# A fused transformer block: another layout for the first norm's factors in DRAM, and other instruction orders on four engines

**Trace summary.** How to read it: one execution, slowest core, us unless ns; L and a number is a source line. 1 busy time by engine, 2 the same in 40 slices (tenths; PEclk the granted TensorE clock), 3 DMA queues, 4 the chain that set the end, 5 groups by cost and what they waited for, 6 DMA issues and landing times.

```text
span 1063.4 us, 24070 instructions
## 1 busy us (share of the span) xinstructions
PE 935.2 (88%) x8988; PEld 797.0 (75%) x8988; DVE 668.0 (63%) x1082; ACT 555.2 (52%) x1255; POOL 458.6 (43%) x394
## 2 busy tenths in 40 slices
PE   5668898979979799797998989989898998979898
PEld 4457686868868588686877878878687886868787
DVE  3737586574865648566575866657476575757743
ACT  4536455544555456454565555556455555644542
POOL 4345335353443434434353443535344353532533
PEclk9769998998989999898999999999899999989999
DMA  4210011011100001101011110101011011100000
GB/s 172 81 30 21 31 38 34 2 40 30 39 30 16 25 28 39 30 20 30 20 40 30 39 30 20 30 20 40 30 39 30 1 39 30 40 10 1 21 21 20
DMA packets 31354, 34.05 MB, mean 32 GB/s; under 512 B 9056, under 2 KB 26656, under 8 KB 31200
## 3 DMA queue, kind: packets, MB, share of 16 engines
q1 hardware_dynamic: 31104, 33.59, 10.2%
q10 hardware_dynamic: 224, 0.10, 0.0%
HBM read 25.27 MB, written 8.42 MB: 32 GB/s over the span
## 4 chain that ended last, share of the span: by engine, by line
PE 68%; issue 14%; ACT 6%; POOL 5%; DVE 3%; DMA 2%; ACTq 1%; POOLq 0%; DVEq 0%; SPq 0%
PE ps L1080 6%; PE ps L1219 6%; PE ps L1081 6%; PE ps L1082 6%; PE ps L1220 5%; PE ps L1225 5%; PE ps L1235 4%; PE ps L1238 4%; PE ps L1236 4%; PE ps L1191 4%; PE ps L1108 3%; PE ps L1181 3%; PE ps L1206 3%; PE ps L1109 3%; PE ps L1111 3%
## 5 line engine op out<-in xcount | busy, mean ns | idle before, releaser
L285 POOL TENSOR_TENSOR h_lo<-h,h_hi 128x512 fp32r<-128x512 f32 x128 | 164.0, 1286 | 165.6 <-ACT h_hi L512 161.7
L291 POOL TENSOR_TENSOR probs<-probs,recip 128x512 f32<-128x512 f32 x128 | 140.2, 1095 | 214.3 <-DVE recip L823 157.8
L834 DVE SCALAR_TENSOR_TENSOR shared<-shared,ps 128x512 f32<-128x512 f32 x128 | 87.6, 685 | 161.0 <-ACT shared L507 159.9
L1080 PE MATMUL ps<-out_w_hi,h_hi 128*128 128x256 f32 x512 | 149.8, 293 | 6.2 <-issue 5.6
L1081 PE MATMUL ps<-out_w_lo,h_hi 128*128 128x256 f32 x512 | 148.1, 289 | 3.2 <-issue 3.2
L1082 PE MATMUL ps<-out_w_hi,h_lo 128*128 128x256 f32 x512 | 147.4, 288 | 0.0
L512 ACT CAST h_hi<-h 128x512 fp32r<-128x512 f32 x128 | 79.1, 618 | 92.9 <-DVE h L841 92.0
L507 ACT ACTIVATE shared<-ps 128x512 f32<-128x512 f32 x128 | 76.4, 597 | 94.5 <-PE ps L1225 91.7
L1219 PE MATMUL ps<-xn_hi,gate_w_hi 128*128 128x512 f32 x256 | 116.2, 454 | 2.6 <-DVE shared L834 1.2
L1220 PE MATMUL ps<-xn_hi,gate_w_lo 128*128 128x512 f32 x256 | 106.4, 416 | 5.0 <-issue 5.0
L1081 PEld LDWEIGHTS ps<-out_w_lo,h_hi 128*128 128x128 f32 x512 | 100.7, 197 | 11.1 <-issue 9.2
(11 more groups left out here) (92 smaller groups left out, 2048.9 us busy)
## 6 DMA issues: line engine op xcount, KB each, us to landing
x_in<-in_x SPq DMA_DIRECT2D x16, 512.0 KB, 3.4
xT_in<-in_xT SPq DMA_DIRECT2D x16, 512.0 KB, 3.3
out<-result SPq DMA_DIRECT2D x15, 512.0 KB, 3.0
inv_all<-inv_rows SPq DMA_DIRECT2D x15, 256.0 KB, 5.0
shared<-in_attT SPq DMA_DIRECT2D x1, 1024.0 KB, 7.6
shared<-in_gateT SPq DMA_DIRECT2D x1, 1024.0 KB, 9.5
shared<-in_hidT SPq DMA_DIRECT2D x1, 1024.0 KB, 4.9
shared<-in_outT SPq DMA_DIRECT2D x1, 1024.0 KB, 5.7
```

The costliest lines, as they stand in the source:

```text
L285: nc.gpsimd.tensor_tensor(h_lo[:, j % KEPT, :], h[:, j % 2, :], h_hi[:, j % KEPT, :].bitcast(F32), ALU.subtract).then_inc(h_lo_done, 1)
L291: nc.gpsimd.tensor_tensor(own, own, recip[:, p % TOGETHER, :].unsqueeze(2).to_broadcast([P, SEQS, L]), ALU.mult).then_inc(divided, 1)
L834: nc.vector.scalar_tensor_tensor(act_g[:, :], act_g[:, :], 1.0, ps[:, GATE, :], ALU.add, ALU.mult).then_inc(silu_done, 1)
L1080: nc.tensor.matmul(dst, a_hi, b_hi, start=first, stop=False, skip_group_check=skip)
```

**Timings so far.**

| what | value |
|---|---|
| median of 3 runs | 1056.92 us (1055.09 to 1058.74) |
| the profiled execution's own time | 1065.48 us |
| its span in the profile | 1063.4 us |
| mean granted TensorE clock | 0.947 of full |
| PE busy | 935.2 us (88%) |
| DVE busy | 668.0 us (63%) |
| ACT busy | 555.2 us (52%) |
| POOL busy | 458.6 us (43%) |

**Reference program.**

```python
# x (128, 64, 256), t = cond_256 (128, 64); 16 heads of 16; HIDDEN = 1024
def _tc_rmsnorm(x, t, gw, gb, bw, bb):
    g = (t @ gw.T + gb)[:, None, :]
    b = (t @ bw.T + bb)[:, None, :]
    inv_rms = rsqrt(mean(x * x, axis=-1, keepdims=True) + EPS)
    return g * x * inv_rms + b
def _attention(x, Wq, Wk, Wv, Wo):      # softmax(q k^T / 4) v, then Wo
...
def _swiglu(x, gate_w, hid_w, out_w):
    return silu(x @ gate_w.T) * (x @ hid_w.T) @ out_w.T
x1 = x + _attention(_tc_rmsnorm(x, t, g1w, g1b, b1w, b1b), Wq, Wk, Wv, Wo)
out = x + x1 + _swiglu(_tc_rmsnorm(x1, t, g2w, g2b, b2w, b2b), gate_w, hid_w, out_w)
```

**Patch.**

- inv1_rows gets the shape 128 x 4, so each partition's 4 factors are written as one run of 16 bytes instead of 4 single values of 4 bytes. The read back copies the same 2 KB to every partition, now with token order p*4 + k.
- scale_rows reads inv1_all with a stride of 4 values, in a four-dimensional view, and writes xn1 in the old token order. It still makes one DVE instruction of 1024 values per partition.
- row_maxima also waits for the shift that last used its slice of row_max.
- The calls in the lists of POOL, ACT, DVE and PE have a new order in all the tile functions. No call is added or dropped. Some of the moves in the steady tile are shown.

```diff
-        inv1_rows = nc.dram_tensor("inv1_rows", (BLK, P), F32, kind="Internal").ap()
+        inv1_rows = nc.dram_tensor("inv1_rows", (P, BLK), F32, kind="Internal").ap()
...
                     sp.wait_ge(inv1_done, t + 2)
-                    sp.dma_start(inv1_rows.rearrange("k p -> p k"), inv1[:, :],
-                                 allow_slow_non_contiguous=True).then_inc(inv1_out, 16)
+                    sp.dma_start(inv1_rows, inv1[:, :]).then_inc(inv1_out, 16)
                     sp.wait_ge(inv1_out, 16 * t + 16)
-                    sp.dma_start(inv1_all[:, :], inv1_rows.rearrange("k p -> (k p)").unsqueeze(0).to_broadcast([P, TOK])
+                    sp.dma_start(inv1_all[:, :], inv1_rows.rearrange("p k -> (p k)").unsqueeze(0).to_broadcast([P, TOK])
                                  ).then_inc(inv1_in, 16)
...
@@ POOL, steady_tile
                 divide(t, 2)
+                next_inverse(t)
                 divide(t, 3)
-                next_inverse(t)
...
                 divide(t, 5)
-                divide(t, 6)
                 low_norm1(t + 1, 0)
                 low_norm1(t + 1, 1)
+                divide(t, 6)
                 divide(t, 7)
...
@@ ACT, steady_tile
                 exp(t, 3)
+                squares1(t + 1)
+                tanh(u, 3)
                 keep_transposed(t, 0)
                 keep_transposed(t, 1)
-                tanh(u, 3)
-                squares1(t + 1)
...
@@ DVE, scale_rows
                 if alone(u):
                     dve.wait_ge(inv1_mm, 1)
-                    factors = ps[:, PAIR, :]
+                    factors = ps[:, PAIR, :].rearrange("p (k q) -> p k q", k=BLK)
                 else:
                     dve.wait_ge(inv1_in, 16 * u)
-                    factors = inv1_all[:, :]
+                    factors = inv1_all[:, :].rearrange("p (q k) -> p k q", k=BLK)
                 wait(dve, xn1_lo_done, CH * u)
-                nc.vector.tensor_tensor(xn1[:, :, :], xT_in[:, :, :], factors.unsqueeze(1).to_broadcast([P, CH, TOK]),
+                nc.vector.tensor_tensor(xn1[:, :, :].rearrange("p c (k q) -> p c k q", k=BLK),
+                                        xT_in[:, :, :].rearrange("p c (k q) -> p c k q", k=BLK),
+                                        factors.unsqueeze(1).to_broadcast([P, CH, BLK, P]),
                                         ALU.mult).then_inc(scaled1, 1)
...
@@ DVE, row_maxima
                 dve.wait_ge(score_mm, ROUNDS * t + p // TOGETHER + 1)
+                wait(dve, shift_done, PAIRS * t + p - TOGETHER + 1)
...
@@ DVE, steady_tile
                 row_maxima(t, 6)
+                reciprocals(t, 4)
+                low_attention(t, 0)
                 shift(t, 5)
-                reciprocals(t, 4)
+                scale_rows(t + 1)
+                reciprocals(t, 5)
+                silu(u, 5)
+                first_norm1(t + 1)
+                shift(t, 6)
                 row_maxima(t, 7)
-                shift(t, 6)
-                low_attention(t, 0)
-                reciprocals(t, 5)
-                scale_rows(t + 1)
+                hidden(u, 5)
+                shift(t, 7)
                 reciprocals(t, 6)
-                first_norm1(t + 1)
-                silu(u, 5)
-                shift(t, 7)
-                hidden(u, 5)
                 reciprocals(t, 7)
...
@@ PE, steady_tile
                 down(u, 2)
+                hid(u, 5)
                 down(u, 3)
-                down(u, 4)
-                hid(u, 5)
+                gate(u, 6)
                 transpose_probs(t, 4)
                 transpose_probs(t, 5)
-                transpose_probs(t, 6)
-                gate(u, 6)
+                down(u, 4)
                 hid(u, 6)
                 project_q(t + 1, 0)
+                transpose_probs(t, 6)
                 transpose_probs(t, 7)
```

More of the change, by code:

```diff
@@ L332, in first_tile @@
                 u = t - 1
+                low_hid_weights()
                 divide(t, 0)
                 divide(t, 1)
+                next_inverse(t)
                 divide(t, 2)
                 divide(t, 3)
-                next_inverse(t)
                 divide(t, 4)
@@ L341, in first_tile @@
                 divide(t, 7)
-                low_hid_weights()
                 low_norm1(t + 1, 0)
@@ L379, in last_tile @@
                 divide(t, 2)
+                low_hidden(u, 1)
                 divide(t, 3)
-                low_hidden(u, 1)
+                low_hidden(u, 2)
                 sum_of_inputs(u)
-                low_hidden(u, 2)
                 divide(t, 4)
+                low_hidden(u, 3)
                 divide(t, 5)
-                low_hidden(u, 3)
                 low_hidden(u, 4)
@@ L400, in after_last @@
                 low_hidden(u, 2)
-                sum_of_inputs(u)
                 low_hidden(u, 3)
                 low_hidden(u, 4)
+                sum_of_inputs(u)
                 low_hidden(u, 5)
@@ L564, in first_tile @@
                 u = t - 1
+                high_hid_weights()
+                keep_input(t)
+                first_values(0)
                 exp(t, 0)
                 exp(t, 1)
-                first_values(0)
-                keep_input(t)
+                squares1(t + 1)
                 exp(t, 2)
+                exp(t, 3)
+                exp(t, 4)
                 keep_transposed(t, 0)
-                exp(t, 3)
                 keep_transposed(t, 1)
-                squares1(t + 1)
+                high_out_weights()
+                exp(t, 5)
+                exp(t, 6)
                 keep_transposed(t, 2)
-                exp(t, 4)
                 keep_transposed(t, 3)
-                exp(t, 5)
-                high_hid_weights()
-                exp(t, 6)
                 high_attention(t, 0)
+                exp(t, 7)
                 keep_transposed(t, 4)
                 keep_transposed(t, 5)
-                exp(t, 7)
-                high_out_weights()
+                second_norm1(t + 1)
+                high_norm1(t + 1, 0)
+                high_norm1(t + 1, 1)
                 keep_transposed(t, 6)
                 keep_transposed(t, 7)
-                second_norm1(t + 1)
-                high_norm1(t + 1, 0)
                 high_attention(t, 1)
-                high_norm1(t + 1, 1)
                 first_keys(t + 1)
@@ L611, in steady_tile @@
                 exp(t, 3)
+                squares1(t + 1)
+                tanh(u, 3)
                 keep_transposed(t, 0)
                 keep_transposed(t, 1)
-                tanh(u, 3)
-                squares1(t + 1)
                 high_hidden(u, 2)
+                tanh(u, 4)
                 keep_transposed(t, 2)
                 keep_transposed(t, 3)
-                tanh(u, 4)
                 high_hidden(u, 3)
-                high_hidden(u, 4)
+                high_attention(t, 0)
                 exp(t, 4)
-                high_attention(t, 0)
                 exp(t, 5)
                 tanh(u, 5)
-                exp(t, 6)
+                high_hidden(u, 4)
                 second_norm1(t + 1)
                 high_norm1(t + 1, 0)
-                exp(t, 7)
                 high_norm1(t + 1, 1)
                 keep_transposed(t, 4)
+                exp(t, 6)
+                exp(t, 7)
+                high_hidden(u, 5)
+                tanh(u, 6)
                 keep_transposed(t, 5)
@@ L634, in steady_tile @@
                 keep_transposed(t, 7)
-                high_hidden(u, 5)
-                tanh(u, 6)
-                first_keys(t + 1)
+                high_hidden(u, 6)
+                tanh(u, 7)
                 first_queries(t + 1)
                 high_attention(t, 1)
-                high_hidden(u, 6)
-                tanh(u, 7)
+                first_keys(t + 1)
                 squares2(t)
+                scale_second(t)
                 high_hidden(u, 7)
-                scale_second(t)
                 second_norm2(t)
@@ L654, in last_tile @@
                 tanh(u, 1)
+                high_hidden(u, 0)
                 exp(t, 1)
-                high_hidden(u, 0)
+                exp(t, 2)
                 tanh(u, 2)
-                exp(t, 2)
+                high_hidden(u, 1)
                 exp(t, 3)
-                high_hidden(u, 1)
+                keep_transposed(t, 0)
+                high_hidden(u, 2)
                 tanh(u, 3)
-                keep_transposed(t, 0)
                 keep_transposed(t, 1)
@@ L665, in last_tile @@
                 keep_transposed(t, 3)
-                high_hidden(u, 2)
                 tanh(u, 4)
@@ L669, in last_tile @@
                 exp(t, 5)
-                high_attention(t, 0)
                 high_hidden(u, 3)
                 high_hidden(u, 4)
+                high_attention(t, 0)
+                tanh(u, 5)
                 exp(t, 6)
-                tanh(u, 5)
+                keep_transposed(t, 4)
                 exp(t, 7)
-                keep_transposed(t, 4)
                 keep_transposed(t, 5)
```

(122 more changed lines are left out.)

**Estimate beforehand.** The prediction took PE to bound the kernel, busy 57.67 of 64.56 us in a steady tile. From 1057 us it took 78 us, 57 of idle time and 21 from the clock, giving 979 us, range 955 to 1015.

**Effect.** The kernel now needs 9.1% less time.

| | before | after |
|---|---|---|
| median, range, runs | 1056.37 us, 1055.09 to 1058.74, 4 | 959.87 us, 959.52 to 960.98, 4 |
| ratio after / before, 95% interval | | 0.9086, 0.9067 to 0.9104 |
| span of the profiled execution | 1063.4 us | 957.5 us |
| PE busy | 935.2 us | 908.0 us |
| PE idle (span less busy) | 128.2 us | 49.5 us |

The change takes 96.5 us off, 9.1%. In the profiled executions the span falls by 105.9 us: 78.7 us of it is idle time of PE, and 27.2 us is PE's own busy time, for the same 8988 products, since more of them run at the high clock.

What follows compares the result with a forecast made beforehand.

Steps and rivals of the forecast that it cites:

- main cause: Write of the factors: as 128 runs of 16 bytes it ends PE's stops and late factors, 62.6 us, of which 57 counted.
- the stops are caused by the write and not by the program's own rhythm: PE's stops ahead of attention products, 45.3 us; other side: loop's own instruction fetch, 1071 us, slower given 0.05.
- the write holds up PE's supply of instructions, so that PE stops: PE ahead of the attention products: instruction supply held up during the write of the factors, 45.3 us in 14 pieces.
- 512 writes are what PE stands behind: Write of the factors: PE's instruction supply is held up behind 512 writes of 4 bytes, 45.3 us of stops.
- 57 us of PE's idle time go: PE's stops at attention products, 45.3 us, plus waits for divided probabilities, 17.3 us: 62.6 us, of which 57 counted.
- late factors: Late factors hold scale_rows on DVE, with reciprocals and divisions behind it; PE waits for divided probabilities, 17.3 us in all.
- 21 us from the clock: Steady tiles: clock 0.95 with the stop, 1.00 without the write; 1.6 of 3.2 us counted for 13 tiles, 21 us.
- the new orders count nothing: Reordered calls in the tiles only move waits between engines that have slack; nothing counted for them.
- the write at 3 us, and no term for a slower scale_rows: Write of the factors in 128 runs of 16 bytes estimated at 3 us; no cost counted for scale_rows.

**Why the prediction was right.**

The forecast was 979 us, with 955 to 1015 as range; 959.87 us was measured. Its direction and its main cause held; one term, and what it says about how the write stops PE, did not.

- The main cause. The old write sends 512 single values of 4 bytes to DRAM and is under way for 8.5 to 11.2 us in each of 15 iterations; the new one sends 128 runs of 16 bytes and lands in 1.4 us in most iterations. With the new layout alone and all orders as before, the kernel took 986.19 us beside 1066.35 us, 80 us less, and the 59 us in which PE had stood without a semaphore (45.3 + 5.6 + 5.0 + 3.2 at four places of its list) had gone. With the old layout and the new orders it took 1029.03 us, and 41.7 us of such stops were back.
- Step: the stops are caused by the write and not by the program's own rhythm. It held, and is shown: the changed kernel with a write of 512 single values that no engine waits for, issued right behind the read of the factors, took 995.58 us, 36 us more. In six iterations of it the attention product was taken up only 8.2 to 8.8 us after the issue.
- Step: the write holds up PE's supply of instructions, so that PE stops. The traces do not bear this out. What they show held up, beside PE itself, is PE's signals. With the unawaited write PE stood without a semaphore for 3.9 us only, but ACT waited 40.2 us in six pieces for semaphores that PE updated 4.0 to 4.6 us after its product had ended, while PE worked on. In the kernel before, five such updates came 5.4 to 7.4 us late, and PE stopped as well, some 3 to 8 us after the write's issue.
- Step: 512 writes are what PE stands behind. It is not their number: 512 runs of 16 bytes at the same place cost nothing (959.84 us), so it is the single value of 4 bytes.
- Why such a write holds PE up stays open. The Trainium skill, Runtime: NRT & Kernel Launch, section Instruction fetch mechanics, has each engine hold a first-in first-out store that a DMA queue of its own refills in blocks of 256 instructions, while the engine works on. By that rule the stops would be refills that came late. The trace of the kernel before speaks against it: its instruction queues move 18 packets of 16 KB and 8 others in the run, but none from 200 to 970 us, where 11 of the 13 stops lie. What is seen is that the stop is not tied to one instruction: PE stops between two of 64 products that need nothing more, and with the old layout and the new orders that place moves from product 26 to 56 over 12 iterations. It also matters what PE does while the write is under way. Issued 11 us later in the iteration the write takes 8.7 to 11.1 us too, but PE makes mostly long products then, signals them in time, and the kernel takes 960.14 us; only in the one iteration where the short products of the attention ran before the write had landed was PE's signal late, by 1.6 us. The trace itself has gaps where the harmful writes are under way: of 240 updates of the write's semaphore the kernel before has 85 on record, the changed kernel all 240. So a hold-up of what PE sends out, its signals and its records, fits better than one of what it takes in. This is argued and not shown, and as each timed execution comes with a recorded span and clock, no run tells how large the stops are without recording.
- Step: 57 us of PE's idle time go. It held: with the layout alone PE's idle time fell from 128.2 to 70.6 us, 57.6 us. Its make-up was off. The stops gave all of their 59 us, and the wait for the divided probabilities nearly nothing, 17.3 to 15.4 us, so late factors were not what mainly set it; in one iteration of the kernel before they did, for 4.6 us. PE's wait for the gate's bank rose at the same time from 1.2 to 7.0 us.
- Step: 21 us from the clock. PE's busy time fell by 24.1 us with the layout alone (935.2 to 911.1), the clock from 0.947 to 0.983.
- Step: the new orders count nothing. This is the term that was mis-sized, and the 19 us by which the forecast was high. On top of the layout they gave 26 us (986.19 to 960 us), and PE's idle time fell from 70.6 to 49.5 us. The waits of PE say where: for the divided probabilities 15.4 to 8.1 us, for the gate's bank (DVE's silu) 7.0 us in 15 pieces to 0.2, for xn1's low part in the first tile 5.0 us to none. With the old write the same orders gave 37 us. They also issue the write 5.05 us and not 2.41 us ahead of the short products of the attention, and PE's stops fell from 59 to 42 us. The two parts alone sum to 117 us and both together gave 106 us (1066 to 960): 11 us overlap.
- Step: the write at 3 us, and no term for a slower scale_rows. The write took 1.4 us in most iterations. The strided scale_rows took 2.03 us and not 1.23 us, 15 times; this lies in DVE's slack, as PE waits for nothing behind it in a steady tile.

**What to carry to other kernels.**

An idle time put down to nothing, in the middle of products that do not wait, should be laid beside the list of transfers: here PE resumed 7.0 to 9.2 us after the issue of a 2 KB write in 13 of 14 iterations, near its landing. Where an engine waits though its producer is done, look up when the producer's semaphore was updated before calling the waiting engine stopped. A transfer's harm is not in its bytes or its packets' busy time; a transposing write of 4-byte values is best turned into runs of 16 bytes, with the stride moved to an engine with slack. Once PE's idle time is a few per cent, a reorder that shaves half a us from a wait in each iteration is worth counting: 21 us of idle time here.

**What the runs showed of the hardware.**

- 512 single values of 4 bytes, 2 KB in all, took 8.5 to 11.2 us from issue to the next step of SP, and 128 runs of 16 bytes took 1.4 us in most iterations. A 512 KB load landed in 3.4 us. For most of the 8.6 us the DMA engines show no work: the share was 0.13 in the 2 us after the issue at 554.11 us and 0.00 from 556 to 562 us.
- While such a write is under way PE can stop, up to 5.9 us in the kernel before, and its semaphore updates can come late: up to 7.4 us after the end of the product there, and 2.5 to 4.7 us with the unawaited write. The engines that wait for them stand meanwhile, ACT up to 7.0 us and, with the old layout and the new orders, DVE up to 3.9 us. The updates on record of ACT, DVE and POOL came within 0.5 us. With runs of 16 bytes no update of PE was more than 0.5 us late.
- The read of the factors behind it took 3.8 us at the median, against 5.0 us behind the 4-byte write, though it moves the same bytes in the same runs.
- A float32 product on DVE whose second operand in SBUF is read at a stride of 4 values took 2.03 us for 1024 values per partition, against 1.23 us without the stride. The Trainium skill, SBUF — State Buffer, section on the DMA port swizzle (the note on SBUF cachelines), says that SBUF has lines of 16 bytes and that each access that crosses to a new line pays; here every value of the factors lies in another line, and the slowdown agrees. The same note counts a stride of 4 fp32 values as free, which this row does not bear out.
- A stop was paid twice: after 3.1 us of it, ended at 562.69 us, the granted clock fell to 0.50 (1.2 GHz) in the stretch from 564 to 566 us.
